# Edge rows loaded into the gather's tile, with a gather that adds, in the first edge stage of a graph network

**Trace summary.** The page is one execution under the profiler, slowest core; times in us unless marked ns, Lnnn a source line. Parts: engine busy times, 40 slices in busy tenths (PEclk is TensorE's granted clock), DMA queues, the critical chain, the costliest instruction groups (busy, mean ns, idle before and its releaser), DMA issues.

```text
span 4839.1 us, 90368 instructions
## 1 busy us (share of the span) xinstructions
PE 3349.8 (69%) x19078; PEld 2509.2 (52%) x19078; DVE 3419.1 (71%) x6193; ACT 3075.0 (64%) x7037; POOL 3635.6 (75%) x3403
## 2 busy tenths in 40 slices
PE   3878777887787777777856666566665666666665
PEld 2544444554444444444435555555555556556563
DVE  7777777777777777777776666666666666667666
ACT  5777777777777777777655555555555555555555
POOL 4777777777777777777457777777777777777775
PEclk9999999999999999999978888888888888888888
DMA  5545544555554555445543333333333333333334
GB/s 182 153 144 144 143 145 144 144 145 146 144 147 145 143 143 146 144 144 144 175 138 98 93 98 94 95 95 95 96 93 99 96 94 95 96 99 99 94 98 141
DMA packets 435745, 601.21 MB, mean 124 GB/s; under 512 B 197768, under 2 KB 199144, under 8 KB 435712
## 3 DMA queue, kind: packets, MB, share of 16 engines
q1 hardware_dynamic: 327504, 376.23, 25.6%
q0 software_dynamic: 108208, 224.66, 18.8%
HBM read 463.98 MB, written 136.54 MB: 124 GB/s over the span
## 4 chain that ended last, share of the span: by engine, by line
POOL 41%; DMA 26%; issue 22%; ACT 3%; PE 3%; DVE 3%; SPq 1%; POOLq 1%; ACTq 1%; DVEq 0%
POOL gathered L370 21%; POOL gathered L335 20%; DMA gathered<-h,idx 15%; DMA idx<-in_src_t 10%; PE bank L534 2%; ACT message L512 1%; ACT start_rows L510 1%; DVE basis L889 1%; SPq L304 0%; DMA gathered<-in_x_rows 0%; ACT message L408 0%; DMA edges<-x_cols 0%; DVE stats L681 0%; DVE newton L690 0%; POOLq L68 0%
## 5 line engine op out<-in xcount | busy, mean ns | idle before, releaser
L335 POOL DMA_INDIRECT gathered<-h,idx x1664 | 1776.1, 1067 | 560.7 <-issue 501.6
L370 POOL DMA_INDIRECT gathered<-h,idx x1664 | 1786.2, 1073 | 522.4 <-issue 461.8
L510 ACT ACTIVATE start_rows<-gathered,cut_start 128x128 f32<-128x128 f32 x1664 | 648.5, 390 | 1015.8 <-DMA gathered<-h,idx 1005.6
L534 PE MATMUL bank<-ident,start_rows 128*128 128x128 f32 x1664 | 348.9, 345 | 892.1 <-ACT message L512 892.1
L534 PE MATMUL bank<-ident,message 128*128 128x128 f32 x3428 | 617.2, 310 | 462.1 <-DVE acc L786 402.5
L534 PEld LDWEIGHTS bank<-ident,message 128*128 128x128 f32 x3428 | 456.1, 160 | 553.5 <-ACT message L436 484.0
L534 PEld LDWEIGHTS bank<-ident,start_rows 128*128 128x128 f32 x1664 | 224.5, 172 | 970.9 <-ACT message L512 704.2
L775 DVE TENSOR_TENSOR message<-gathered,edges 128x512 f32<-128x512 f32 x416 | 288.8, 694 | 599.3 <-DMA gathered<-h,idx 598.3
L512 ACT ACTIVATE message<-gathered,cut_rest 128x128 f32<-128x128 f32 x1664 | 641.9, 386 | 0.0
L431 ACT ACTIVATE logs<-logs 128x1024 f32<-128x1024 f32 (+1 forms) x418 | 440.0, 1053 | 184.5 <-DVE logs L767 184.4
L436 ACT ACTIVATE message<-message 128x512 f32<-128x512 f32 x416 | 262.0, 630 | 451.4 <-DVE message L775 449.1
(11 more groups left out here) (107 smaller groups left out, 5894.9 us busy)
## 6 DMA issues: line engine op xcount, KB each, us to landing
edges<-in_edge SPq DMA_DIRECT2D x416, 256.0 KB
filtered_edges<-filtered SPq DMA_DIRECT2D x416, 256.0 KB
edges<-filtered_edges SPq DMA_DIRECT2D x416, 256.0 KB
gathered<-h,idx POOLq DMA_INDIRECT x3328
idx<-in_src_t SPq DMA_DIRECT2D x832, 2.0 KB
h<-message SPq DMA_DIRECT2D x50, 256.0 KB, 2.1
dist_parts<-dist_parts SPq DMA_DIRECT2D x416, 3.0 KB
gathered<-in_x_rows SPq DMA_DIRECT2D x25, 256.0 KB, 2.7
```

The source lines that it names most:

```text
L335: pool.indirect_dma_start(out=ga[u][:, t * P:(t + 1) * P], out_offset=None, in_=h0_dram, in_offset=bass.IndirectOffsetOnAxis(ap=idx[u][:, ...
L370: pool.indirect_dma_start(out=ga[u][:, t * P:(t + 1) * P], out_offset=None, in_=h1_dram, in_offset=bass.IndirectOffsetOnAxis(ap=idx[u][:, ...
L510: nc.scalar.activation(start_rows[k][:, t * P:(t + 1) * P], ga[u][:, t * P:(t + 1) * P], ACT.Copy, scale=cut_start[:, bass.ds(s * T + t, 1)])
L534: last = nc.tensor.transpose(out_bank[:, t * P:(t + 1) * P], tile_of(t), ident[:])
```

**Timings so far.**

| | before |
|---|---|
| median time, us | 4846.39 (4832.43 to 4854.59, 3 runs) |
| profiled execution, us | 4840.93 (span 4839.1) |
| busy | PE 69%, DVE 71%, ACT 64%, POOL 75% |
| DMA, mean | 124 GB/s |
| first edge stage, 1000 to 1500 us: busy | PE 399.66, DVE 369.60, ACT 362.41, POOL 387.82 us |
| its DMA share and rate | 0.51, 146 GB/s |
| granted TensorE clock there | 0.98 |

**Task.**

```python
h = jnp.maximum(_layernorm(x, axis=-1), 0.0)
# first layer
msg = jax.nn.relu(h[src] + edge_attr)
aggr = jax.ops.segment_sum(msg, dst, num_segments=N)
z = (1.0 + eps) * h + aggr
x = x + (jax.nn.relu(z @ W1 + b1) @ W2 + b2)
h = jnp.maximum(_layernorm(x, axis=-1), 0.0)
# second layer
bf = jnp.exp(-gamma * (dist[:, None] - muk) ** 2)
bf = _ssp(bf @ W1 + b1)
bf = _ssp(bf @ W2 + b2)
cut = _smooth_cutoff(dist)[:, None]
msg = h[src] * edge_feat * bf * cut
node_h = jax.ops.segment_prod(msg, dst, num_segments=N)
x = x + _ssp(node_h @ W3 + b3)
```

**Patch.** The edge rows of a batch are loaded straight into the tile that the gather writes, and the gather adds the node rows to what lies there. The sum on VectorE is gone, and ScalarE's relu reads the gather's tile. The other copy of the edge rows, which TensorE transposes for the filter, is still loaded. The index load stands before the new load in SyncE's order; the gather waits for both.

```diff
@@ SyncE, edges_0
                 if live(s, 0, NB):
                     wait(sp, g0_in[u], fills(s, u, 4, 64) - 64)
                     sp.dma_start(idx[u][:], src_t[bass.ds(s, 1)].rearrange("a p t -> (a p) t")).then_inc(idx0_in[u], 16)
+                    wait(sp, relu0, s - 3)
+                    sp.dma_start(ga[u][:], edge[bass.ds(s, 1)].rearrange("a p c -> (a p) c")).then_inc(edges_in[u], 16)
...
                 if live(s, 2, NB):
                     b, r = s - 2, (u - 2) % 4
-                    wait(sp, added, b - 3)
                     wait(sp, e_turned, b - 3)
@@ GpSimd, gather_0
                 wait(pool, idx0_in[u], fills(s, u, 4, 16))
-                wait(pool, added, s - 3)
+                wait(pool, edges_in[u], fills(s, u, 4, 16))
                 pool.sem_inc(gathers_due, 1)
                 for t in range(T):
                     pool.indirect_dma_start(
                         out=ga[u][:, t * P:(t + 1) * P], out_offset=None, in_=h0_dram,
-                        in_offset=bass.IndirectOffsetOnAxis(ap=idx[u][:, t:t + 1], axis=0)).then_inc(g0_in[u], 16)
+                        in_offset=bass.IndirectOffsetOnAxis(ap=idx[u][:, t:t + 1], axis=0), compute_op=ALU.add).then_inc(g0_in[u], 16)
@@ ScalarE, edges_0
                     b, k = s - 2, u % 2
-                    wait(act, added, b + 1)
-                    nc.scalar.activation(mb[k][:], mb[k][:], ACT.Relu).then_inc(relu0, 1)
+                    r = (u - 2) % 4
+                    wait(act, g0_in[r], fills(b, r, 4, 64))
+                    wait(act, win0, b - 1)
+                    nc.scalar.activation(mb[k][:], ga[r][:], ACT.Relu).then_inc(relu0, 1)
@@ VectorE, edges_0
                     k = u % 2
-                    wait(dve, g0_in[u], fills(s, u, 4, 64))
-                    wait(dve, e_in[u], fills(s, u, 4, 16))
-                    V.tensor_tensor(mb[k][:], ga[u][:], eb[u][:], ALU.add).then_inc(added, 1)
+                    wait(dve, win0, s - 1)
                     V.tensor_tensor(rows(hot[k]), rows(iota), place[...],
                                     ALU.is_equal).then_inc(hot0, 1)
```

More of the change, by code:

```diff
@@ L195, in program @@
         dist_in, g0_in, filt_out = sems("dist_in", 4), sems("g0_in", 4), sems("filt_out", 2)
-        added, hot0, relu0, turned0, win0, acc0 = (sem(n) for n in (
-            "added", "hot0", "relu0", "turned0", "win0", "acc0"))
+        edges_in = sems("edges_in", 4)
+        hot0, relu0, turned0, win0, acc0 = (sem(n) for n in (
+            "hot0", "relu0", "turned0", "win0", "acc0"))
         spread, squared, basis = sem("spread"), sem("squared"), sem("basis")
```

**Predicted.** The prediction took GpSimd's gathers to bound the first edge stage, at 5.5 us a batch. The time before plus about 210 us for the longer tile loop with its 256 KB load gave 5060 us, range 4835 to 5700 us.

**Outcome.** Change in run time: +16.5%.

The changed kernel took 5640.44 us (median; 5639.57 to 5642.47, 4 runs) against 4840.94 us before (4832.43 to 4854.59, 4 runs). The ratio is 1.165, 95% interval 1.162 to 1.168: about 800 us slower. The profiled executions have spans of 5637.8 and 4839.1 us, 798.7 us apart.

What follows compares the result with a forecast made beforehand.

Steps and rivals of the forecast that it cites:

- What bounds the stage: First edge stage: four GpSimd gathers a batch at 1.37 us each, 5.5 us a batch, about 2280 us for 416 batches.
- The tile's loop has no slack: Loop over four tiles: 21.4 us already fills four batches; relu and 256 KB load add 2.1/4 us a batch, about 210 us.
- The 15 us: Tile loop before the change: time from issue of a batch's last gather (1501.10) to the start of its sum (1516.10).
- reload of 2.3 us: Tile loop before the change: from a landing through the index load (1511.31) to the batch four on (1513.59).
- The adding gather's own price: First-stage gather must also read the tile; unpriced by any row, 166 us if each gather lengthens by 0.1 us.
- Removing the VectorE sum buys close to nothing: First edge stage: the removed sum is 289 us of VectorE work off the path, so its removal gains almost nothing.
- rival for a faster kernel: GpSimd's first-stage gathers fall to their shortest, 0.95 + 0.30 us, gaining 200 us, about 4650 us; chance of faster 0.06.

**Why the prediction was right in direction and wrong in size.**

**Main cause.** A gather that adds keeps GpSimd longer than one that overwrites, and GpSimd alone sets the pace of this stage. The shortest gather went from 948 to 1547 ns, the mean from 1067 to 1550 ns; times 1664 gathers that is 802.5 us, and the kernel got 800 us slower. The mean grew less than the shortest because the stretching of single gathers is gone: the mean stood 119 ns above the shortest before and stands 3 ns above it after. With only the gather changed to an adding one, the kernel before took 5725 us against 4852 us; with only that undone, the changed kernel took 4761 us.

**What bounds the stage: right.** The prediction took GpSimd's gathers, four a batch at 1.07 us and 0.30 us before each, as the limit. That held before (5.5 us a batch) and after (7.4 us): GpSimd's idle time ahead of these gathers is 560.7 and 561.5 us.

**The tile's loop has no slack: wrong, and it was the main term.** The forecast had 15 us pass between the issue of a batch's last gather and its landing, so that four batches in flight just filled the ring of four tiles, and charged 210 us for the fill by a 256 KB load. The 15 us came from pairing a gather with the wrong batch's sum. Counting shows it. These two answers of the trace of before list the gathers and the sums that started up to 1499 us.

```profile
L335 POOL DMA_INDIRECT gathered<-h,idx x1029: 948/956/1957, 88.9 to 1498.4; - x172
...
L775 DVE TENSOR_TENSOR message<-gathered,edges x256: 684/693/754, 109.7 to 1494.7; 128x512 f32<-128x512 f32 x128
```

The timeline goes on as follows.

```profile
1497.13 0.96 POOL L335 DMA_INDIRECT gathered<-h,idx  x1 [0.30 <-issue]
1498.39 1.15 POOL L335 DMA_INDIRECT gathered<-h,idx  x1 [0.30 <-issue]
...
1499.89 0.69 DVE L775 TENSOR_TENSOR message<-gathered,edges 128x512 f32<-128x512 f32 x1 [1.18 <-DMA gathered<-h,idx]
```

The sum at 1499.89 is the 257th and needs 4 x 257 = 1028 gathers; the 1029th began at 1498.39 and the 1028th, one before it, at 1497.13. So landing took 2.8 us from the start of the last gather, not 15, and GpSimd is about one batch ahead, not four. The gather at 1501.10, which the forecast took for the last of a batch, is the 1031st, the third of its batch, and the sum of that batch starts at 1504.88. The forecast's reload of 2.3 us is a wrong pair as well: the index load at 1511.31 is the 263rd, and the gather at 1513.59 the 1040th, the last of batch 260.

In the changed kernel the page gives 3.5 us for landing. A tile's round there is 5.6 us from its first gather's start to its last's, 3.5 for landing, 0.8 for the relu with its wait and 2.6 for the load, some 12.5 us, where four batches give 29.6 us. Hence the load's cost of nothing: with gathers that overwrite, a kernel with neither the sum nor the load took 0.981 of the time before, the one with the load and no sum 0.982.

**The adding gather's own price: named, but put at nothing in the sum.** This is the step that made the forecast fail. It said that no row prices the gather that reads the tile as well, tried 0.1 us a gather, 166 us in all, and left even that out: 5060 us is the time before and the 210 us of the load. The price measured 873 us in the kernel before (5725 against 4852 us) and 879 us in the changed one (5640 against 4761 us), or 0.53 us a gather. That is less than the 0.60 us by which the shortest gather grew, since the adding gathers were stretched less. It was also looked for in the wrong place, in the reading and writing of the tile. The time is on GpSimd: halving the features per row left the median gather at 1547 ns, and halving the rows brought it only to 1413 ns. Nor is a full queue holding GpSimd back: at the start of the stage, with no earlier gathers in the queue, the changed kernel's gathers ran as follows (timeline: start, duration, engine, line).

```profile
91.63 2.98 POOL L337 DMA_INDIRECT gathered<-h,idx  x1 [55.08 <-issue]
...
94.91 1.57 POOL L337 DMA_INDIRECT gathered<-h,idx  x1 [0.30 <-issue]
96.78 1.54 POOL L337 DMA_INDIRECT gathered<-h,idx  x1 [0.30 <-issue]
98.63 1.54 POOL L337 DMA_INDIRECT gathered<-h,idx  x1 [0.30 <-issue]
```

From the second gather on, each takes what each takes 1400 us later. The Trainium skill, "DMA: Bandwidth & Descriptors", section "SWDGE vs HWDGE vs iDMA", says that an accumulate during a DMA can only be issued from GpSimd, where software computes the descriptors. The trace agrees as far as it goes: the time appears as GpSimd's busy time.

**Removing the VectorE sum buys close to nothing: wrong.** It was judged by VectorE's time, which is off the path. But without the sum the kernel took 4754 us against 4847 us, because the gathers on GpSimd became shorter, 1018 ns in place of 1067; 1664 x 49 ns is 82 us. That kernel's gathers overwrite, and it has no second load. This about 90 us is in the changed kernel too and hides a tenth of what the adding gathers cost. The forecast's rival for a faster kernel had named this, GpSimd coming closer to its shortest gathers, with 4650 us; alone it reached 4754 us.

The predicted 5060 us thus holds 210 us of a cost that isn't there, where 880 us of another and a gain of 90 us belong. That the kernel came out slower, as forecast, was in part luck: the term that carried the forecast is absent, and the one that was only named carried the result.

**What to carry to other kernels.**

Where GpSimd's gathers set the pace, an option on the gather is paid on the critical engine even if the work it replaces was free: here 0.53 us a gather, 2.1 us a batch, replaced a sum of 0.69 us a batch whose removal is worth 0.2 us a batch (90 us in all). Ask for the price of one such instruction before anything else. Before a ring is called tight, count how many instructions of producer and consumer have started by the same moment; two events that lie next to each other in time needn't belong to the same batch, in a timeline or in the chain that ended last.

**What the runs showed of the hardware beyond this.**

**An adding gather is cut into more packets, but the packets don't explain its time.** All 3328 gathers of both stages of the kernel before made 108208 packets, 32.5 each. Taking half of them, 54104, for the untouched stage leaves 240472 in the changed kernel, 144.5 a gather, for the same megabytes. With adding gathers of half the rows it was 188080 - 54104 = 133976, or 80.5 a gather: 64 fewer packets for 64 fewer rows, yet only 134 ns less on GpSimd. What GpSimd does in the remaining time of an adding gather stays open.

**A gather's time on GpSimd goes with what VectorE runs beside it, and when.** In the timeline of before, two gathers, one beside little VectorE work and one beside the compare that makes the one-hot matrix (L776):

```profile
1510.56 0.95 POOL L335 DMA_INDIRECT gathered<-h,idx  x1 [0.30 <-issue]
1511.17 0.69 DVE L775 TENSOR_TENSOR message<-gathered,edges 128x512 f32<-128x512 f32 x1 [2.28 <-DMA gathered<-h,idx]
1511.78 0.68 DVE L776 TENSOR_TENSOR hot<-iota,place 128x512 f32<-128x512 f32 x1
1511.82 1.46 POOL L335 DMA_INDIRECT gathered<-h,idx  x1 [0.30 <-issue]
```

The Trainium skill, "SBUF — State Buffer", section "Who interferes with whom", says that a two-input VectorE sum with both inputs in SBUF contends with GpSimd's reads. That would fit the 49 ns by which the mean gather shrank without the sum; the case doesn't settle it.

It also matters in which part of the gather the VectorE instruction starts. Below stand a gather and the compare beside it (L778), first in the changed kernel, then in the run whose adding gathers took 64 features a row.

```profile
1505.29 1.55 POOL L337 DMA_INDIRECT gathered<-h,idx  x1 [0.30 <-DMA idx<-in_src_t]
1506.40 0.69 DVE L778 TENSOR_TENSOR hot<-iota,place 128x512 f32<-128x512 f32 x1
...
1505.64 1.93 POOL L337 DMA_INDIRECT gathered<-h,idx  x1 [0.30 <-DMA idx<-in_src_t]
1506.29 0.69 DVE L778 TENSOR_TENSOR hot<-iota,place 128x512 f32<-128x512 f32 x1
```

The timelines from 1000 to 1480 us show it throughout. In the changed kernel 64 compares start 0.91 to 1.21 us into a gather, and all of these gathers take their usual 1.55 us. In the run with 64 features 44 of 249 gathers take 1.94 to 2.06 us, and in each of them a compare starts 0.66 to 0.80 us after the gather; the other 18 that have a compare beside them, starting 0.78 to 0.90 us in, take 1.55 us, as do all with none. These 44 account for the 83 ns by which that run's mean gather is longer. No run left the compare out, so that it does the stretching is argued from this timing and not shown.
